# Transformer block on 8 cores: q, k and v by heads through DRAM, or straight from SBUF to SBUF

### What is the reference?

```python
# per core: x (1024, 576), cond (576); H = 16 heads, DH = 36, MLP = 2304
ada = silu(c) @ ada_w + ada_b
shift_msa, scale_msa, gate_msa, shift_mlp, scale_mlp, gate_mlp = jnp.split(ada, 6, axis=1)
x = x + gate_msa * _attention(_modulate(_layernorm(x), shift_msa, scale_msa), qkv_w, qkv_b, proj_w, proj_b)
x = x + gate_mlp * _mlp(_modulate(_layernorm(x), shift_mlp, scale_mlp), fc1_w, fc1_b, fc2_w, fc2_b)

def _attention(x, qkv_w, qkv_b, proj_w, proj_b):
    n, t, d = x.shape
    qkv = (x @ qkv_w + qkv_b).reshape(n, t, 3, H, DH)
    q, k, v = (qkv[:, :, 0], qkv[:, :, 1], qkv[:, :, 2])
    attn = jnp.einsum('nthd,ntkd->nthk', q * scale, k)   # over the 16 heads of one token
    attn = jax.nn.softmax(attn, axis=-1)
    out = jnp.einsum('nthk,ntkd->nthd', attn, v)
    return out.transpose(0, 2, 1, 3).reshape(n, t, d) @ proj_w + proj_b
```

### What does the change do?

The DRAM tensor and both kinds of loads from it are gone. From its output slot (now 4 slots instead of 3) each tile is sent by 3, 6 or 2 DMAs from SBUF straight to its rows of the q, k and v tiles by heads. For this the host orders the columns of the qkv weight and bias anew, so that a full tile holds 16 head dimensions of 8 heads; the two remainder tiles hold the last 4 dimensions of all heads. v has room for two whole quarters instead of two tiles of 128 tokens, and its tokens are no longer rearranged in the copies of ScalarE and VectorE. The staging room of the qkv weight is laid out as two separate halves. The first round of a quarter waits for the sends of the quarter's last four tiles. The tiles are dealt anew: one each in rounds 0 to 4, two each in rounds 7 to 13 and 15 to 21. The room that the program keeps for GpSimd's DMA descriptors is set to 4096.

```diff
-TILES_BESIDE = [1, 2, 2, 2, 2, 1, 2, 1, 2, 1, 2, 2, 2, 2, 1, 2, 1, 2, 1, 1, 1, 0, 0, 0, 0, 0, 0, 0, 0, 0, 0, 0, 0, 0, 0]
-HALVES_BESIDE = [0, 0, 0, 0, 0, 0, 0, 0, 0, 0, 0, 0, 0, 0, 0, 0, 0, 0, 0, 0, 1, 1, 1, 1, 1, 0, 1, 1, 0, 0, 0, 1, 1, 1, 0]
+TILES_BESIDE = [1, 1, 1, 1, 1, 0, 0, 2, 2, 2, 2, 2, 2, 2, 0, 2, 2, 2, 2, 2, 2, 2, 0, 0, 0, 0, 0, 0, 0, 0, 0, 0, 0, 0, 0]
+HALVES_BESIDE = [0, 0, 0, 0, 0, 0, 0, 0, 0, 0, 0, 0, 0, 0, 0, 0, 0, 0, 0, 0, 0, 0, 1, 1, 1, 1, 1, 1, 1, 0, 0, 1, 1, 1, 0]
...
     E = P // HEADS
+    OUT = 4
...
-        qkv_dram = nc.dram_tensor("qkv_by_features", (NQ, 2, 3 * D, QT), F16).ap()
...
-        big = sb("big", [P, 2 * WQ + 4 * SLOT + 2 * HEADS * P], F16)
+        big = sb("big", [P, 2 * WQ + 6 * SLOT], F16)
         wq_h = big[:, 0:WQ].rearrange("p (c n) -> p c n", c=KC)
         wq_l = big[:, WQ:2 * WQ].rearrange("p (c n) -> p c n", c=KC)
         qk_in = big[:, 2 * WQ:2 * WQ + 4 * SLOT].rearrange("p (s k h t) -> p s k h t", s=2, k=2, h=HEADS)
         v_in = big[:, 2 * WQ + 4 * SLOT:].rearrange("p (s h t) -> p s h t", s=2, h=HEADS)
+        PAIR, FULL = HEADS // 2, 4
+        ROWS, V_TILE = P // PAIR, 2 * FULL + 1

         qk_block = qk_in.rearrange("p s k h (e b) -> p s k (h e) b", e=E)
-        v_block = v_in.rearrange("p s h (e j) -> p s (h e) j", e=E)
-        wq_stage = big[:, 2 * WQ:4 * WQ].bitcast(F32).rearrange("p (c n) -> p c n", c=KC)
+        v_block = v_in.rearrange("p s h (e b) -> p s (h e) b", e=E)
+        WQ_HALVES = (slice(0, FT // 2 * P), slice(FT // 2 * P, 3 * D))
+        stage_f = big[:, 2 * WQ:4 * WQ].bitcast(F32)
+        WQ_SPLIT = KC * (FT // 2) * P
+        wq_stage = [at.rearrange("p (c n) -> p c n", c=KC) for at in (stage_f[:, 0:WQ_SPLIT], stage_f[:, WQ_SPLIT:])]
...
-        qkv_out = sb("qkv_out", [P, 3, 2, QT], F16)
+        qkv_out = sb("qkv_out", [P, OUT, 2, QT], F16)
...
-        def by_tiles(a):
-
-            return a.rearrange("p (e i j) -> p i e j", i=TQ, e=E)
+        SENT = [6 if f == 2 * FULL else 3 if f < 2 * FULL else 2 for f in range(FT)]

         def stores_done(n):

-            return 16 * (n // 3 + 1)
+            return sum(16 * SENT[u % FT] for u in range(n % OUT, n + 1, OUT))
...
             for half, cols in enumerate(WQ_HALVES):
                 for c in range(KF):
-                    sp.dma_start(wq_stage[:, c, cols], qkv_w[c * P:(c + 1) * P, cols]).then_inc(wq_in[half][c], 16)
+                    sp.dma_start(wq_stage[half][:, c, :], qkv_w[c * P:(c + 1) * P, cols]).then_inc(wq_in[half][c], 16)
                 for r in (slice(0, REM), slice(REM, P)):
-                    sp.dma_start(wq_stage[r, KF, cols], qkv_w[KF * P:D, cols]).then_inc(wq_in[half][KF], 16)
+                    sp.dma_start(wq_stage[half][r, KF, :], qkv_w[KF * P:D, cols]).then_inc(wq_in[half][KF], 16)
...
-            def load_qk(c, first, end):
-
-                if first == 0:
-                    for u in range((c + 1) * FT - 3, (c + 1) * FT):
-                        sp.wait_ge(qkv_stored[u % 3], stores_done(u))
-                    if c >= 2:
-                        sp.wait_ge(s_mm, (c - 1) * GQ)
-                for k, r, part in ((0, 0, 1), (0, 1, 0), (0, 2, 0), (1, 0, 0), (1, 1, 0), (1, 2, 1))[first:end]:
-                    sp.dma_start(qk_in[r * DH:(r + 1) * DH, c % 2, k], by_head[c][part][k]).then_inc(qk_loaded[c % 2], 16)
-
-            def load_v(tile):
-
-                if tile >= 2:
-                    sp.wait_ge(v_mm, 4 * (tile - 1))
-                at = slice(tile % TQ * P, tile % TQ * P + P)
-                for part, row in ((1, 0), (0, DH)):
-                    sp.dma_start(v_in[row:row + DH, tile % 2, :, :], by_head[tile // TQ][part][2][:, :, at]).then_inc(v_loaded[tile % 2], 16)
+            def send(a, f):
+
+                u, s = a * FT + f, a % 2
+                high, low = qkv_out[:, u % OUT, 0, :], qkv_out[:, u % OUT, 1, :]
+
+                def rows(part, first, end, dst):
+
+                    sp.dma_start(dst, part[first:end]).then_inc(qkv_stored[u % OUT], 16)
+
+                if f < 2 * FULL:
+                    k, half, at = f // FULL, f % FULL // 2 * PAIR, f % 2 * ROWS
+                    for r, part in enumerate(((low, high, high), (high, high, low))[k]):
+                        rows(part, 0, P, qk_in[r * DH + at:r * DH + at + ROWS, s, k, half:half + PAIR])
+                elif f == 2 * FULL:
+                    for k, parts in enumerate(((low, high, high), (high, high, low))):
+                        for r, part in enumerate(parts):
+                            rows(part, k * REM, (k + 1) * REM, qk_in[r * DH + 2 * ROWS:(r + 1) * DH, s, k, :])
+                elif f < FT - 1:
+                    half, at = (f - V_TILE) // 2 * PAIR, (f - V_TILE) % 2 * ROWS
+                    for r, part in enumerate((low, high)):
+                        rows(part, 0, P, v_in[r * DH + at:r * DH + at + ROWS, s, half:half + PAIR])
+                else:
+                    for r, part in enumerate((low, high)):
+                        rows(part, 0, REM, v_in[r * DH + 2 * ROWS:(r + 1) * DH, s, :])

             for n, (step, a, b) in enumerate(order):
                 if step == "H":

-                    u, m = a * FT + b, features(b)
-                    sp.wait_ge(u_low, u + 1)
-                    dst = qkv_dram[a, :, b * P:b * P + m, :].rearrange("k f t -> f k t")
-                    sp.dma_start(dst, qkv_out[0:m, u % 3, :, :]).then_inc(qkv_stored[u % 3], 16)
+                    if a >= 2 and b == 0:
+                        sp.wait_ge(s_mm, (a - 1) * GQ)
+                    if a >= 2 and b == V_TILE:
+                        sp.wait_ge(v_mm, (a - 1) * GQ)
+                    if a == 1 and b == 0:
+                        sp.wait_ge(wq_low, 2 * KC)
+                    sp.wait_ge(u_low, a * FT + b + 1)
+                    send(a, b)
                 if step == "H" and a == 0 and b in ADA_LOADS:
                     load(ADA_LOADS[b])
                 if step == "H" and a == 0 and 5 <= b < 9:
@@ -502,20 +510,8 @@
                     slot, k = (b - 5) // 2, (b - 5) % 2
                     sp.wait_ge(wq_low, 2 * KC)
                     sp.wait_ge(consts_set, CONSTANTS)
-                    sp.dma_start(qk_in[QK:QKM, slot, k], mask[:, k].unsqueeze(1).broadcast_to([E, HEADS, QT])).then_inc(qk_loaded[slot], 16)
-
-                if step == "H" and a > 0 and 1 <= b <= 2:
-                    load_qk(a - 1, 3 * (b - 1), 3 * b)
-                if (step, a, b) == ("H", NQ - 1, FT - 1):
-                    load_qk(a, 0, 6)
-                if (step == "H" and a > 0 and b == 3) or (step, a, b) == ("H", NQ - 1, FT - 1):
-                    c = a if b == FT - 1 else a - 1
-                    whole[c] = n
-                    for tile in (TQ * c, TQ * c + 1):
-                        if tile < 2 or ("S", 4 * (tile - 2) + 3, 0) in order[:n]:
-                            load_v(tile)
-                if step == "S" and a % 4 == 3 and a // 4 + 2 < NT and (a // 4 + 2) // TQ in whole:
-                    load_v(a // 4 + 2)
...
-                    if n >= 3:
-                        act.wait_ge(qkv_stored[n % 3], stores_done(n - 3))
-                    dst, src = qkv_out[0:m, n % 3, 0, :], ps[0:m, fill_bank("U", a, b), 0:QT]
-                    if b >= V_TILE:
-                        dst, src = dst.rearrange("p (i e j) -> p i e j", i=TQ, e=E), by_tiles(src)
-                    act.activation(dst, src, ACT.Copy, scale=QSCALE / WSCALE).then_inc(u_high, 1)
+                    if n >= OUT:
+                        act.wait_ge(qkv_stored[n % OUT], stores_done(n - OUT))
+                    act.activation(qkv_out[0:m, n % OUT, 0, :], ps[0:m, fill_bank("U", a, b), 0:QT], ACT.Copy, scale=QSCALE / WSCALE).then_inc(u_high, 1)
...
-                    dst, src, top = qkv_out[0:m, n % 3, 1, :], ps[0:m, fill_bank("U", a, b), 0:QT], qkv_out[0:m, n % 3, 0, :]
-                    parts = [(dst, src, top)]
-                    if b >= V_TILE:
-                        parts = [(dst[:, i * P:(i + 1) * P].rearrange("p (e j) -> p e j", e=E), by_tiles(src)[:, i],
-                                  top[:, i * P:(i + 1) * P].rearrange("p (e j) -> p e j", e=E)) for i in range(TQ)]
-                    for dst, src, top in parts:
-                        last = dve.scalar_tensor_tensor(out=dst, in0=src, scalar=QSCALE / WSCALE, in1=top, op0=ALU.mult, op1=ALU.subtract)
-                    last.then_inc(u_low, 1)
+                    dve.scalar_tensor_tensor(out=qkv_out[0:m, n % OUT, 1, :], in0=ps[0:m, fill_bank("U", a, b), 0:QT], scalar=QSCALE / WSCALE,
+                                             in1=qkv_out[0:m, n % OUT, 0, :], op0=ALU.mult, op1=ALU.subtract).then_inc(u_low, 1)
...
                     c, tile, j0 = a // GQ, a // 4, a % 4 * 4
                     s = c % 2
-                    if a % 4 == 0:
-                        pe.wait_ge(v_loaded[tile % 2], 32 * (tile // 2 + 1))
                     if a % GQ == 0:
```

(60 more changed lines are left out.)

### Where does the old version spend its time?

How to read it: one execution, slowest core, us unless ns; L and a number is a source line. 1 busy time by engine, 2 the same in 40 slices (tenths; PEclk the granted TensorE clock), 3 DMA queues, 4 the chain that set the end, 5 groups by cost and what they waited for, 6 DMA issues and landing times.

```text
span 531.6 us, 11306 instructions; the slowest of 8 cores (516.6 to 531.6 us)
## 1 busy us (share of the span) xinstructions
PE 456.5 (86%) x3883; PEld 371.6 (70%) x3883; DVE 264.0 (50%) x596; ACT 183.9 (35%) x454; POOL 100.3 (19%) x87
## 2 busy tenths in 40 slices
PE   3656869799749958991989999999999999999996
PEld 0145658587548846881767778888888888888885
DVE  0573696654646825573776775535432543242223
ACT  1153442274536635661663243211311121111110
POOL 4400251203899500003630000000000000000000
PEclk9958897789779988997878999999999999999999
DMA  7999756716994579149330020001000100010001
GB/s 163 258 231 267 219 172 152 167 30 166 213 226 129 150 175 218 49 79 157 112 114 1 2 91 1 2 1 46 1 2 1 46 1 2 1 46 1 1 2 46
DMA packets 50366, 49.71 MB, mean 94 GB/s; under 512 B 13242, under 2 KB 41411, under 8 KB 50182
## 3 DMA queue, kind: packets, MB, share of 16 engines
q1 hardware_dynamic: 48886, 43.65, 33.4%
q0 software_dynamic: 1424, 5.33, 3.8%
HBM read 39.26 MB, written 9.44 MB: 92 GB/s over the span
## 4 chain that ended last, share of the span: by engine, by line
PE 59%; DMA 16%; SPq 11%; DVE 6%; issue 5%; ACT 2%; DVEq 0%; ACTq 0%
PE ps L1222 20%; PE ps L1250 19%; DMA qkv_by_features<-qkv_out 9%; PE ps L1112 6%; DMA big<-qkv_by_features 5%; SPq L481 5%; PE ps L1194 4%; PE ps L1144 3%; DMA big<-L_cond_qkv_w 2%; PE ps L1036 2%; SPq L497 2%; PE ps L1160 2%; SPq L489 2%; SPq L381 1%; DVE qkv_out L881 1%
## 5 line engine op out<-in xcount | busy, mean ns | idle before, releaser
L1250 PE MATMUL ps<-big 128*128 128x288 f16 x864 | 117.0, 286 | 0.0
L1250 PEld LDWEIGHTS ps<-big 128*128 128x128 f16 x864 | 84.4, 98 | 19.5
L771 ACT ACTIVATE big<-ps,f_bias 128x256 f32<-128x256 f32 x72 | 34.0, 474 | 169.8 <-PE ps L1222 163.5
L1112 PE MATMUL ps<-xh,big 128*128 128x256 f16 (+1 forms) x504 | 74.4, 300 | 16.3 <-DVE qkv_out L881 11.2
L984 DVE CAST big<-big 128x256 f16<-128x256 f32 x72 | 21.1, 293 | 114.2 <-ACT big L771 114.1
L1112 PEld LDWEIGHTS ps<-xh,big 128*128 128x128 f16 (+1 forms) x504 | 52.8, 107 | 27.7 <-issue 18.5
L1144 PE MATMUL ps<-big 116*128 116x128 f16 x128 | 34.9, 407 | 23.5 <-DMA big<-qkv_by_features 19.7
L1222 PE MATMUL ps<-xh,w_l 128*128 128x256 f16 x360 | 51.1, 273 | 0.0
L1222 PE MATMUL ps<-xh,w_h 128*128 128x256 f16 x360 | 51.1, 273 | 0.0
L881 DVE SCALAR_TENSOR_TENSOR qkv_out<-ps,qkv_out 128x256 f16<-128x256 f32 (+2 forms) x76 | 24.4, 346 | 46.2 <-ACT qkv_out L721 46.2
L1222 PE MATMUL ps<-xl,w_h 128*128 128x256 f16 x288 | 43.2, 273 | 0.0
(11 more groups left out here) (151 smaller groups left out, 672.6 us busy)
## 6 DMA issues: line engine op xcount, KB each, us to landing
big<-qkv_by_features SPq DMA_DIRECT2D x24, 288.0 KB
qkv_by_features<-qkv_out SPq DMA_DIRECT2D x52, 128.0 KB, 4.3
tok<-L_cond_fc_w POOLq DMA_DIRECT2D x9, 576.0 KB, 6.8
w_l<-L_cond_ada_w SPq DMA_DIRECT2D x8, 576.0 KB, 9.6
stage_gates<-L_cond_fc_w SPq DMA_DIRECT2D x6, 576.0 KB, 5.9
big<-qkv_by_features SPq DMA_DIRECT2D x16, 144.0 KB
big<-L_cond_qkv_w SPq DMA_DIRECT2D x4, 448.0 KB, 11.5
tok<-x SPq DMA_DIRECT2D x8, 216.0 KB, 14.4
```

What stands on the lines that cost most here:

```text
L771: act.activation(gelu[:, m % 3, :], ps[:, fc1_bank(m), 0:QT], ACT.Gelu, bias=f_bias[:, m:m + 1], scale=1 / WSCALE).then_inc(gelu_done, 1)
L1112: last = pe.matmul(ps[0:m, bank, 0:QT], wa[:, b * P:b * P + m], xa[:, quarter(a)], start=(i == 0), stop=(i == PASSES - 1))
L1250: last = pe.matmul(ps[:, 2 * u + k, 0:HALF], ga[:, m % 3, u * P:(u + 1) * P], wa[:, m, k * HALF:(k + 1) * HALF], start=(m == 0 and i == 0) ...
```

### How fast was the old version?

| | |
|---|---|
| time, median of 3 runs (lowest to highest) | 535.6 us (534.49 to 562.36) |
| span of the profiled execution, slowest core | 531.6 us |
| spans of the 8 cores | 516.6 to 531.6 us |
| busy: TensorE matmul, VectorE, ScalarE, GpSimd | 456.5, 264.0, 183.9, 100.3 us |
| DMA packets, bytes | 50366, 49.71 MB |
| chain that ended last | PE 59%, DMA 16%, SPq 11%, DVE 6%, issue 5%, ACT 2% |

### What happened to the run time?

Faster: a run takes 4.1% less time than it did.

The changed kernel took 512.8 us (median of 4 runs, 511.9 to 513.54) against 535.4 us for the kernel before in the same comparison. The ratio is 0.9587, 95% interval 0.9556 to 0.9618: 22.6 us less.

A forecast was written before the change was run, and what follows sets the result against it. Up to the MLP at 305 us TensorE was taken as the engine with most work, idle 46.5 us in four windows; 535.6 - 19.7 - 5 - 3 + 2 gave about 510 us, range 499 to 525.

The forecast's parts named there:

- The main cause: First score matmuls of three quarters, 36 to 254 us: waits for DRAM loads vanish, nearly all of 19.7 us back.
- The fourth slot and emptier queues: Matmuls of new tiles wait 11.2 us for copies out of PSUM; a fourth slot and fewer queued bytes return about 5.
- the way to the other side: SyncE's 160 sends at 1.5 us each fill 240 us, slots free late, tiles stall: about 548 us; held unlikely.
- Rounds without a tile: Rounds 5, 6 and 14, now without a tile to fill them: about 2 us lost.
- Clock and queues: Windows from 36 to 254 us: fewer q, k, v packets help weight loads, smaller gaps raise the clock: some 3 us.

### Why was the prediction right on the time, and in which steps it missed?

Forecast were 510 us (499 to 525) and faster by over 2%; measured were 512.8 us, 22.6 less than before. The main cause was named rightly. Of the terms beside it the one for the fourth slot failed, the cost of the sends was missing, and the near hit of the sum is in part luck.

**The main cause: the first score matmul of quarters 1 to 3 no longer waits for loads from DRAM.** Forecast were 19.7 us, the wait in the trace of the slowest core; that was the largest of the eight, their mean is 16.6. With only those loads left out of the old kernel, all else as before (so that attention worked on quarter 0's data throughout), the mean span of cores 4 to 7 fell by 19.2 us, 522.8 to 503.6, and the stretch from the first to the last score matmul from 166.5 to 145.9 us. The change brought that stretch to 150.1 us. The rows of those same four cores had a wait of 16.0 us, so the removed wait gave back its row and some 3 us more. With a fourth slot in the old kernel the wait was 21.0 us and leaving the loads out gave 20.5 (519.8 to 499.3), so a row of this kind was good to about 3 us here.

It was not the new deal of tiles: the gain of 19.2 us came with the old deal. With the new deal and the trip through DRAM kept, loads issued right behind a quarter's last store, the kernel took 560.4 us, and the score matmuls waited 42.7 us for loads on its slowest core; part of that is where the loads were put. It was not the traffic either: with every tile also stored to DRAM the changed kernel moves the bytes of the old one (49.73 and 49.71 MB) and took 517.2 us, 4.4 more than without.

The prediction said only that the loads wait for a quarter's last store. The chain of the slowest core before shows what the time behind that store was (start us, us, what):

```profile
228.90 2.13 DMA qkv_by_features<-qkv_out
...
231.16 0.31 SPq L481
...
232.65 2.53 SPq L481
...
239.93 1.72 SPq L489
...
241.69 10.32 DMA big<-qkv_by_features
...
252.46 1.10 PE ps L1144 x4
```

SyncE issues six loads of q and k and the first of v one after another, 10.5 us from 231.16 to 241.69, and the last of these transfers lands 10.3 us later. So about half of the time is issue. Whether the trip through DRAM could have been kept with fewer loads, or with loads issued from a second engine, was not tried: the runs show that the loads were the cost, not that direct sends are the only way out.

**The fourth slot and emptier queues: forecast 5 us of gain in the waits behind the copies. This step failed.** That wait did not shrink: from 11.2 us on the slowest core before to 13.3 on the slowest after. In the mean of all eight cores it went from 8.4 to 10.0. Two effects met which I had taken as one. A tile now leaves in 2, 3 or 6 sends instead of one store, 160 issues of 0.58 us at the median, and its output slot, the buffer that holds the tile's copy, is free only when the last has landed. That costs time: with three slots the changed kernel reached its first score matmul at 111.0 us (mean of cores 4 to 7) where the old one did at 105.4, and took 526.5 us in its best run. The fourth slot gives it back, 104.8 us and 512.8 us. Net gain ahead of round 0, the first of attention: 0.6 us. I had the slot's worth too small (10.7 us in the mean span of cores 4 to 7 with direct sends, 13.7 by the times, against 3.0 us by the spans and 4 to 5 by the times in the kernel before, which took 530.2 us with four slots) and had priced the longer hold of a slot at nothing, though I named it as the way to the other side.

The Trainium skill, in SBUF — State Buffer, section The DMA setup-cost knee, says that each DMA pays about 2 us that do not scale with its bytes, and that a loop of 64 KiB transfers therefore moves at some 30% of the rate of a large one. The sends here are mostly of 64 KB where the store was of 128 KB, and the three sends of a q or k tile move 192 KB together. The loss with three slots points the same way, but no run here separates that fixed part from SyncE's issue time, from the larger number of bytes or from the 16 partitions on which such a send ends.

**Rounds without a tile: forecast 2 us lost. The wait that they were to bring grew by 5.3 us; what the rounds cost was not isolated.** In the trace after, these lines of core 1 fall in the new empty rounds 5, 6 and 14 (start us, us, engine line; idle before in brackets):

```profile
131.44 0.18 PE L1158 MATMUL ps<-v_blk,probs_h 128*128 128x37 f16 x1 [0.56 <-DVE att L906]
...
136.29 0.19 PE L1158 MATMUL ps<-v_blk,probs_h 128*128 128x37 f16 x1 [2.39 <-DVE att L906]
...
182.99 0.19 PE L1158 MATMUL ps<-v_blk,probs_h 128*128 128x37 f16 x1 [4.30 <-DVE att L906]
```

That is 7.3 us. With no tile to work on, TensorE waits for the softmax chain, whose last link for this matmul is VectorE's output of the group before. Over the eight cores the wait of this matmul rose from a mean of 3.8 to 9.1 us, so 5.3 us more. The old deal had a tile in each of these rounds. But an empty round is not enough for the wait: the changed kernel with three slots has the same empty rounds, and there this matmul waited 4.4 us in the mean of the eight cores. From 145 to 195 us, around round 14, it waited 0.3 us and the tile matmuls waited 7.9 us for copies; with four slots the same stretch (140 to 190 us) has 3.6 and 1.6 us. So the empty rounds show only where nothing else has held TensorE back before, and no run changes the deal alone with direct sends and four slots. The old deal can't be had back with the direct sends as they stand: it puts quarter 2's first tiles in rounds 3 and 4, and their place is read until round 7. That is argued from the order of work and wasn't tried.

**Clock and queues: forecast 3 us.** The clock rose: between 206 and 254 us, where the slowest core had waited 12.8 us for the loads of quarters 2 and 3, the granted clock of the slowest core goes from 0.88 to 1.00, and all eight cores have 0.96 to 1.00 there, where they had 0.86 to 0.93. What a gap costs beyond itself is seen in the tile matmuls of core 1 after the change (idle before in brackets):

```profile
57.57 2.08 PE L1099 MATMUL ps<-xh,big 128*128 128x256 f16 x9 [8.41 <-DVE qkv_out L868]
...
60.36 1.15 PE L1099 MATMUL ps<-xh,big 128*128 128x256 f16 x9
```

The same nine matmuls take 2.08 us right behind a gap of 8.41 us and 1.15 us about 3 us later. The granted clock is 0.50 from 57.60 to 59.60 us and 1.00 from 60.40 to 61.40, which are the clock's two levels, 1.2 and 2.4 GHz. What came back of this over the whole kernel can be read from TensorE's busy time, as the traces have the same 3883 matmuls: its mean over the eight cores fell from 453.2 to 449.3 us. That is 3.9 us, near the 3 forecast (1.8 us on cores 4 to 7 alone, 451.9 to 450.1). With only the loads left out of the old kernel it fell by 2.4 us on cores 4 to 7 (451.9 to 449.5), most of the 3.2 us that this kernel gained beyond its wait. The part of the term that stood for the weight loads was not measured by itself.

**The sum.** Where the old kernel without the loads and with four slots has a span of 499.3 us on cores 4 to 7, the changed kernel has 506.1. The 6.8 us between them are the price of the direct sends, the new deal and the rest of the change together: 5.4 in the stretch of the score matmuls (150.1 against 144.7), where the empty rounds lie, and 1.6 ahead of it (104.8 against 103.2). Step by step, in the same mean: leaving out the loads gives 19.2 us (522.8 to 503.6), sends and new deal in their place with three slots cost 13.2 (503.6 to 516.8), and the fourth slot gives 10.7 back (516.8 to 506.1), 16.7 us in all. The forecast had 5 us for the slot and 2 us of cost. It came within 3 us of the time because a gain taken too small (the slot) and costs taken too small (sends and deal) nearly cancelled, and because its rows were those of the slowest core, which gained more than the mean: against the mean of the eight cores, 16.7 us, the forecast gain of 25.6 was 9 us too large. That part of the hit is luck.

**The way to the other side**, SyncE flooded by 160 issues, did not come: the median issue was 0.582 us instead of the 1.5 it needed, and the queue still waited 50.3 us for copies. (The 548 us given for this case does not follow from its 240 us of sends; they are 22 us more than the stretch of 218.) With each tile's store added on top, that wait was down to 17.7 us and the time up by only 4.4 us.

### What carries over to other kernels?

A wait that stands at the head of each stage and ends with a load of data that the core itself has just stored is worth about what its row says (16.0 us of wait gave 19.2, 21.0 gave 20.5), but read the row on the cores that are compared, look at how much of the wait is the issue of the loads, and price what takes its place: more and smaller DMAs hold their source buffer until the last has landed, so count buffers by that time and not by the number of tiles. Moving work earlier to give a load more lead needs the load's whole time as lead; two to three rounds were not enough here for loads that took 22.4 us, and rounds that lose their filler work can uncover the latency chain beneath, once nothing else holds the engine up. A buffer's worth must be measured in the form that it serves: the same fourth slot gave 3 us of span in one form and 10.7 in the other.

### What did the runs show of the hardware that I had not expected?

A send of 64 KB from SBUF to SBUF took SyncE longer to issue than a store of 128 KB to DRAM, 0.582 against 0.394 us at the median, though it has half the bytes; the store's longest, 3.038 us, is above the send's 2.126. The kind of DMA does not settle it: in the changed kernel with each tile also stored, where each store is issued right behind sends, the medians are 0.592 us for the stores and 0.598 for the sends, though the shortest store still took 0.368 us and the shortest send 0.546. Of the loads that the change removed, one of q or k cost SyncE 0.571 us at the median and one of v 1.210, up to 2.778 and 2.462.

The Trainium skill, in SBUF — State Buffer, section SBUF size: 192, 224, or 256?, tells of 16 KiB per partition reserved for DMA descriptors. The kernel before with a fourth slot has GpSimd's descriptor room cut to 4096 to make space, and GpSimd's own loads of 576 KB landed in 6.4 us at the median there, where they took 6.8 before. No run here shows a cost of cutting it for the 13 loads that GpSimd issues.
